# Unit lengths of a clustering stage computed inside its normalisation, and a mean over images summed chunk by chunk

## What was changed

Stage 6 gets its own ScalarE and VectorE functions for the norm. They take the length of the normed vector from the same variance, so the second pass of squares and averages is gone: the centred chunk in PSUM is multiplied once by the reciprocal deviation (into `flat`) and once by the reciprocal length (into the unit vectors). A chunk's length uses the buffer `silu`. In TensorE's order the average of chunk i stands ahead of the centring of chunk i + 2 for this stage, and a PSUM bank is free when the unit vectors have been written. The transposes wait for all eight chunks. In stage 5 the sum over images is made chunk by chunk between the norm's multiplies, and it now stands ahead of the batch-norm constants on VectorE.

```diff
@@ take_mean_off
                 pe.wait_ge(normed, ln_count[s] + CREDIT + i - 3)
+                if s == 6:
+                    pe.wait_ge(c6.unit, i - 3)
@@ variance_pe
                 pe.wait_ge(log_ready, base + i - 1)
+                if s == 6:
+                    pe.wait_ge(c6.len_in, i - 1)
@@ norm_pe
             for i in range(NCH):
+                if s == 6:
+                    variance_pe(pe, s, i)
                 if i + 2 < NCH:
                     take_mean_off(pe, s, i + 2)
-                variance_pe(pe, s, i)
+                if s != 6:
+                    variance_pe(pe, s, i)
@@ stage 5
-        def dense_feat_dve(dve, m, step):
-            norm_done(dve, m.s)
-            img = [flat[:, b * PIX:(b + 1) * PIX] for b in range(B)]
-            step(nc.vector.tensor_tensor(m.feat, img[0], img[1], ALU.add))
-            step(nc.vector.tensor_tensor(m.feat, m.feat, img[2], ALU.add))
-            step(nc.vector.tensor_tensor(m.feat, m.feat, img[3], ALU.add))
+        def norm5_dve(dve, m, step):
+            def feat_add(i):
+                part = m.feat[:, (i % CPB) * CH:(i % CPB + 1) * CH]
+                norm_done(dve, 5, i)
+                step(nc.vector.tensor_tensor(part, chunk(flat, i - CPB) if i < 2 * CPB else part, chunk(flat, i), ALU.add))
+            for i in range(NCH):
+                norm_mult(dve, 5, i)
+                if i > CPB:
+                    feat_add(i - 1)
+            feat_add(NCH - 1)
             nc.vector.tensor_scalar(m.feat, m.feat, 1.0 / B, None, ALU.mult).then_inc(m.feat_ready, 1)
@@ stage 6
+        def norm6_act(act):
+            def length_log(i):
+                nr = silu[:, i % 2]
+                act.wait_ge(c6.len_in, i + 1)
+                nc.scalar.activation(nr, nr, ACT.Ln, scale=float(C) * RAISE).then_inc(c6.len_log, 1)
+            def length_exp(i):
+                nr = silu[:, i % 2]
+                act.wait_ge(c6.len_log, i + 1)
+                nc.scalar.activation(nr, nr, ACT.Exp, scale=-0.5, bias=c6.raised[:, 0:1]).then_inc(c6.len_ready, 1)
+            nc.scalar.preload_act_table_set(LN_EXP)
+            act.wait_ge(c6.ones, 1)
+            square_act(act, 6, 0)
+            square_act(act, 6, 1)
+            for i in range(NCH):
+                log_act(act, 6, i)
+                if i + 2 < NCH:
+                    square_act(act, 6, i + 2)
+                length_log(i)
+                exp_act(act, 6, i)
+                length_exp(i)
+
+        def norm6_dve(dve):
+            loaded(dve, "vlad")
            for i in range(NCH):
                nc.vector.memset(c6.rows[i][:, :, C:C + 1], 1.0)
            nc.vector.memset(c6.raised[:], 0.5 * float(np.log(RAISE))).then_inc(c6.ones, 1)
+            def longer(i):
+                dve.wait_ge(log_ready, ln_count[6] + i + 1)
+                if i >= 2:
+                    dve.wait_ge(c6.unit, i - 1)
+                nc.vector.tensor_scalar(silu[:, i % 2], ps[4 + i % 2][:], 1e-24 * 1e-6 / C, None, ALU.max).then_inc(c6.len_in, 1)
+            for i in range(NCH):
+                if i:
+                    norm_mult(dve, 6, i - 1)
+                longer(i)
+                if i:
+                    dve.wait_ge(c6.len_ready, i)
+                    nc.vector.tensor_tensor(chunk(v6.compact, i - 1), ps[(i - 1) % 4][:], silu[:, (i - 1) % 2], ALU.mult).then_inc(c6.unit, 1)
+            norm_mult(dve, 6, NCH - 1)
            dve.wait_ge(c6.len_ready, NCH)
            nc.vector.tensor_tensor(chunk(v6.compact, NCH - 1), ps[(NCH - 1) % 4][:], silu[:, (NCH - 1) % 2], ALU.mult).then_inc(c6.unit, 1)
@@ vlad_pe
-            for i in range(NCH):
-                pe.wait_ge(c6.sq_done, i + 1)
-                if i >= 2:
-                    pe.wait_ge(c6.len_in, i - 1)
-                nc.tensor.matmul(ps[4 + i % 2][:], mean[:], squares[:, i % 2], start=True, stop=True).then_inc(c6.ss, 1)
             norm_done(pe, 6)
+            pe.wait_ge(c6.unit, NCH)
@@ vlad_act
-            for i in range(NCH):
-                norm_done(act, 6, i)
...
-                nc.scalar.activation(squares[:, i % 2], chunk(flat, i), ACT.Square).then_inc(c6.sq_done, 1)
-                if i:
-                    length(i - 1)
-            length(NCH - 1)
@@ vlad_dve
-            for i in range(NCH):
...
-                dve.wait_ge(c6.len_ready, i + 1)
-                nc.vector.tensor_tensor(chunk(v6.compact, i), chunk(flat, i), rstd[:, i % 2], ALU.mult).then_inc(c6.unit, 1)
+            norm_done(dve, 6)
```

More of the change, by code:

```diff
@@ new lines, in norm6_dve @@
+        def norm6_dve(dve):
+            loaded(dve, "vlad")
+            for i in range(NCH):
+                nc.vector.memset(c6.rows[i][:, :, C:C + 1], 1.0)
+            nc.vector.memset(c6.raised[:], 0.5 * float(np.log(RAISE))).then_inc(c6.ones, 1)
+            def longer(i):
[3 more added lines that the diff above has]
+                nc.vector.tensor_scalar(silu[:, i % 2], ps[4 + i % 2][:], 1e-24 * 1e-6 / C, None, ALU.max).then_inc(c6.len_in, 1)
+            for i in range(NCH):
+                if i:
[5 more added lines that the diff above has]
+            norm_mult(dve, 6, NCH - 1)
+            dve.wait_ge(c6.len_ready, NCH)
+            nc.vector.tensor_tensor(chunk(v6.compact, NCH - 1), ps[(NCH - 1) % 4][:], silu[:, (NCH - 1) % 2], ALU.mult).then_inc(c6.unit, 1)
@@ L1921, in vlad_act @@
                 nc.scalar.copy(v6.raw[:, u], ps[u][:]).then_inc(v6.raw_sb, 1)
-            act.wait_ge(c6.ss, NCH)
             for u in range(CPB):
@@ L1945, in vlad_dve @@
         def vlad_dve(dve, step):
-            loaded(dve, "vlad")
-            for i in range(NCH):
[L1948 to L1963, removed]
-                dve.wait_ge(c6.len_ready, i + 1)
-                nc.vector.tensor_tensor(chunk(v6.compact, i), chunk(flat, i), rstd[:, i % 2], ALU.mult).then_inc(c6.unit, 1)
+            norm_done(dve, 6)
             dve.wait_ge(c6.unit, NCH)
@@ L2244, in _ @@
             for s in range(1, last):
-                if s != 2:
+                if s == 6:
+                    norm6_act(act)
+                elif s != 2:
                     norm_act(act, s)
@@ L2288, in _ @@
             for s in range(1, last):
-                if s > 2:
+                if s == 6:
+                    norm6_dve(dve)
+                elif s == 5:
+                    norm5_dve(dve, layer[5], step)
+                elif s > 2:
                     norm_dve(dve, s)
@@ L2306, in _ @@
                         dense_setup_dve(dve, m, step)
-                        dense_feat_dve(dve, m, step)
                     gates_dve(dve, m, step)
```

## The program it belongs to

```python
# stage 5: experts with gates from the mean over the images
t = _ln_t(t)                                  # (t - mean) / sqrt(var + 1e-5)
feat = jnp.mean(x, axis=0)                    # mean of the 4 images
w = jax.nn.softmax(feat @ Wr + br, axis=-1)   # 8 gates per pixel
...
# stage 6: clustering of the pixels
v = _ln_c(x)                                  # (x - mean) / sqrt(var + 1e-6)
xn = l2norm(v, axis=1)                        # v / max(|v|, 1e-12)
sa = softmax(conv2d(xn, conv_up_w, conv_up_b, 1), axis=1)
up = einsum("nkl,ncl->nkc", sa_flat, x_flat) - sum(sa_flat)[:, :, None] * centroids
...
h = relu(conv2d(concat([v, up_map]), t1_w, t1_b, 0))
x = x + relu(conv2d(h, t2_w, t2_b, 0))
```

## The kernel as it stood

| | before |
|---|---|
| median of 3 runs | 1487.83 us (1483.11 to 1494.07) |
| the profiled execution, own time | 1489.0 us |
| its span in the trace | 1486.9 us |
| granted TensorE clock, mean | 0.866 |
| busy: TensorE, VectorE, ScalarE, GpSimd | 1171.6, 812.2, 718.9, 593.8 us |
| norm of stage 6, ScalarE: square (L241), exponential (L250), each | 0.592, 0.629 us |
| norm of stage 6, VectorE: multiply (L278), each | 0.692 us |
| unit lengths, VectorE: bound (L1955), multiply (L1965), each | 0.692, 0.683 us |
| VectorE idle before the multiplies of stage 5's norm (L278) | 11.4 us |

### One profiled run, no edit

The page is one execution under the profiler, slowest core; times in us unless marked ns, Lnnn a source line. Parts: engine busy times, 40 slices in busy tenths (PEclk is TensorE's granted clock), DMA queues, the critical chain, the costliest instruction groups (busy, mean ns, idle before and its releaser), DMA issues.

```text
span 1486.9 us, 19160 instructions
## 1 busy us (share of the span) xinstructions
PE 1171.6 (79%) x5315; PEld 730.9 (49%) x5315; DVE 812.2 (55%) x1961; ACT 718.9 (48%) x1545; POOL 593.8 (40%) x605
## 2 busy tenths in 40 slices
PE   7466667664685998977589978699997886799993
PEld 3354555444554876743334445344442345576662
DVE  2797786768666322237567735355554337443333
ACT  4454433343355443437333466565657355455543
POOL 4777777777403777750000000000000000677773
PEclk9686767866587999989799999899999896799996
DMA  7678778769411111146576400110001102111115
GB/s 209 214 231 278 234 240 280 227 206 304 150 33 45 52 49 52 50 115 179 145 171 149 98 1 0 54 61 1 0 0 71 57 1 57 40 50 50 53 49 173
DMA packets 118067, 164.58 MB, mean 111 GB/s; under 512 B 23764, under 2 KB 81256, under 8 KB 117485
## 3 DMA queue, kind: packets, MB, share of 16 engines
q0 software_dynamic: 32128, 93.24, 20.2%
q1 hardware_dynamic: 85551, 69.60, 17.1%
q10 hardware_dynamic: 288, 0.52, 0.1%
HBM read 143.68 MB, written 20.54 MB: 110 GB/s over the span
## 4 chain that ended last, share of the span: by engine, by line
PE 51%; DVE 15%; POOL 12%; issue 9%; DMA 7%; ACT 6%; SPq 0%; POOLq 0%; DVEq 0%; ACTq 0%
POOL arena L2331 8%; PE bank L816 7%; PE bank L833 5%; DVE spare L2062 4%; PE bank L1098 4%; PE bank L1108 4%; PE bank L1103 4%; PE bank L609 4%; PE bank L604 3%; PE bank L824 3%; PE bank L226 3%; PE bank L237 2%; DMA y_rows<-scaled,sparse_index 2%; POOL arena L940 2%; PE bank L1512 2%
## 5 line engine op out<-in xcount | busy, mean ns | idle before, releaser
L2331 POOL DMA_INDIRECT arena<-quad_table,index x256 | 250.2, 977 | 89.7 <-issue 74.3
L2062 DVE SCALAR_TENSOR_TENSOR spare<-arena,corner,spare 128x128 f32<-128x128 f32 x768 | 225.9, 349 | 72.6 <-ACT spare L1616 65.6
L940 POOL DMA_INDIRECT arena<-x_rows,sparse_index x142 | 137.6, 969 | 226.0 <-DVE sparse_index L796 183.3
L816 PE MATMUL bank<-wbig,arena 128*128 x426 | 170.2, 509 | 0.0
L945 POOL DMA_INDIRECT y_rows<-scaled,sparse_index x142 | 143.3, 1009 | 48.1 <-issue 38.4
L1512 PE MATMUL bank<-hid,deform_w 128*128 128x128 f32 x558 | 116.3, 395 | 42.8 <-ACT hid L1626 42.8
L1512 PEld LDWEIGHTS bank<-hid,deform_w 128*128 128x128 f32 x558 | 108.8, 300 | 52.7 <-ACT hid L1626 52.7
L833 PE MATMUL bank<-wbig,hid 128*128 (+1 forms) x994 | 134.2, 275 | 0.0
L1616 ACT ACTIVATE spare<-arena,corner 128x128 f32<-128x128 f32 x256 | 85.2, 396 | 92.1 <-DMA arena<-quad_table,index 72.3
L1506 PE MATMUL bank<-ident,spare 128*128 128x128 f32 x279 | 57.6, 339 | 90.7 <-DVE spare L2062 90.7
L833 PEld LDWEIGHTS bank<-wbig,hid 128*128 128x128 f32 (+1 forms) x994 | 122.1, 192 | 0.2 <-issue 0.2
(11 more groups left out here) (329 smaller groups left out, 2226.5 us busy)
## 6 DMA issues: line engine op xcount, KB each, us to landing
arena<-gates_dram SPq DMA_DIRECT2D x5, 2048.0 KB, 14.3
arena<-gates_dram SPq DMA_DIRECT2D x5, 1280.0 KB, 13.3
wbig<-_L_conv_embedding_inputs SPq DMA_DIRECT2D x16, 392.0 KB, 6.1
quad_table<-rowmaj SPq DMA_DIRECT2D x16, 256.0 KB, 4.4
arena<-quad_table,index POOLq DMA_INDIRECT x256, 3.8
x_rows<-rowmaj SPq DMA_DIRECT2D x16, 256.0 KB, 2.4
xpad<-y_rows SPq DMA_DIRECT2D x16, 256.0 KB, 3.4
flat<-y_rows SPq DMA_DIRECT2D x16, 256.0 KB, 4.2
```

Of the source, the lines that this page charges most:

```text
L816: mm = nc.tensor.matmul(ps[1 + 2 * part + j % 2][:, 0:wide], t_.x[:, j % 2], wbig[:, at], start=True, stop=True)
L940: nc.gpsimd.indirect_dma_start(out=t_.xin[:, j % GATHER_RING], out_offset=None, in_=m.x_rows, in_offset=row).then_inc(t_.gathered[j % GATH ...
L2062: ins = nc.vector.scalar_tensor_tensor(dst, src, w, dst, ALU.mult, ALU.add)
L2331: nc.gpsimd.indirect_dma_start(out=quads(u, k), out_offset=None, in_=d.table[t // IT], in_offset=row).then_inc(d.gathered[u][k // 3], 16)
```

## Expected

The prediction took the chain of waits through stages 5 and 6 as the bound, with ScalarE bounding stage 6's pass. Its sum was 1487.8 - 5.0 (stage 5) - 6.7 (stage 6) = 1476 us, between 1468 and 1484 us.

## Measured

Change in run time: -0.59%.

| | before | after |
|---|---|---|
| median | 1486.98 us (20 runs) | 1477.79 us (20 runs) |
| ratio after / before, 95% interval | | 0.9941 (0.9925 to 0.9957) |
| span of the profiled execution | 1486.9 us | 1472.7 us |
| busy: TensorE, VectorE, ScalarE | 1171.6, 812.2, 718.9 us | 1149.5, 810.6, 714.0 us |
| granted TensorE clock, mean | 0.866 | 0.876 |

The kernel is faster by 9.2 us by the medians, 0.6%, and the interval lies clear of 1. One of the 20 executions after took 3927.32 us; it is counted in the median but not in the ratio, and all others lie between 1473.60 and 1485.74 us. The two profiled spans differ by 14.2 us, more than the kernels do, so they must be cut into stretches before they are compared.

What follows compares the result with a forecast made beforehand.

Steps and rivals of the forecast that it cites:

- Stage 5: 5.0 us forecast: Stage 5, norm to router: averaging over images by chunk lets the router start near 945.0 us instead of 949.99, 5 us gained.
- Stage 6, per chunk: Stage 6's single pass: ScalarE's five instructions, 3.25 us end to end less some overlap, bound it at 3.1 us per chunk.
- Stage 6, the start: Stage 6's first logarithm starts near 1126.2 us, because memsets now come first.
- The sum: Stage 6: first logarithm, eight chunks 24.8 us, last multiply 0.7 us, pass end about 1151.5 us, then transposes 4.85 us.
- The transposes: Stage 6, before the convolution: all eight transposed chunks wait for the pass's end, then take 4.85 us as before.
- stage 6's forecast of 6.7 us: Stage 6, up to the convolution: it starts at 1156.4 us instead of 1163.05 us, 6.7 us gained.
- The way to the other side: Stage 6's loop: ScalarE and VectorE waits reach 5 us a chunk, the pass takes 40 us, kernel ends near 1492 us.

## Afterwards

### Why the prediction was right, with terms that missed

The forecast was 1476 us between 1468 and 1484 us, with the likeliest outcome within 1% of before; the measured median was 1477.79 us against 1486.98 us, ratio 0.9941 (0.9925 to 0.9957). The forecast was a gain of 11.7 us from a base of 1487.8 us; the medians give 9.2 us from 1486.98 us, so a base 0.8 us too high hid a part of the miss. The main cause of the gain is that two stretches on the critical path got shorter: stage 5's way from the norm to the router by 4.2 us, because the sum over the images is made inside the norm and ahead of the batch-norm constants, and stage 6's norm and unit lengths by 3.3 us up to the convolution, because one pass over the eight chunks takes the place of two, with about 1 us more behind it. Run apart, the first alone gave the ratio 0.998 (0.9963 to 0.9997), the second alone 0.9957 (0.994 to 0.9974); their product is 0.9937.

**Stage 5: 5.0 us forecast, 4.2 us measured.** The step was that the additions fit into VectorE's idle time in the norm and only one addition and the scaling stay behind the last multiply. In the trace two additions and the scaling do. That is the order of the code: chunk 6's addition is issued behind chunk 7's multiply, and chunk 7's addition behind that, so the step miscounted; the addition too many costs 0.61 us. The other 0.3 us is that VectorE's 11.4 us idle time is spread over the norm, while the last multiplies come close together and now alternate with additions (0.69 and 0.61 us): the last multiply starts 13.5 us after the first instead of 13.3 us. Idle time of a stage is not idle time at its end. About half of the 4.2 us comes from the batch-norm constants: before, 2.1 us lay between the end of the last multiply and the first addition (945.55 us), in which VectorE waited for ScalarE's table load and made the constants, and the chain after has nothing of it. The two halves were not run apart. That the router's earlier start would be kept through the experts held: that stretch, 172.5 us long, stayed within 0.6 us.

**Stage 6, per chunk: 3.1 us forecast, 3.09 us measured, with half the right reason.** The forecast named ScalarE as the bound, at 3.25 us for five instructions end to end less a little overlap. In fact their starts lie only 0.5 to 0.6 us apart where nothing is waited for, and ScalarE alone needs 2.67 us: that was measured with the lower bound on VectorE taken out. The other 0.4 us is ScalarE waiting for that bound, which takes 0.69 us between the two logarithms and is only partly hidden by the next square. So the forecast had ScalarE's own part 0.4 us too long and its wait at nothing; that the two errors cancel to 0.01 us is luck. The Trainium skill, "ScalarE: Activation LUTs", What ACT_TABLE_LOAD costs, states 186 ns and 0.833 ns an element for an activation with immediate operands, 93 ns more for a bias read from memory, and about 93 ns of overlap between neighbours. The trace agrees: 613 and 706 ns for the exponential without and with such a bias on 512 elements, and starts 0.53 us apart from the length logarithm to the exponential (1119.93 and 1120.46 us).

**Stage 6, the start: 0.2 us forecast, 2.1 us measured.** The sum put the first logarithm 3.7 us after the last expert matmul (3.5 us before); it came after 5.6 us. The forecast saw that the memsets now come first, but not what stands ahead of them in VectorE's queue: the last additions of stage 5 to the residual, which end 3.6 us after that matmul. ScalarE sat idle for 2.5 us at its first square. With the wait moved to the first instruction that reads the constant, the pass ended 2.9 us earlier and the convolution came 2.1 us earlier.

**The transposes: 4.85 us carried over, 5.86 us measured.** The forecast took their duration from a stretch with a granted clock of 0.79. Now TensorE has had no matmul for 7.7 us when they start (before, the idle times between the averages ahead of them were about 1 us or less), and the granted clock there is 0.62, mostly the lower of the two levels, 1.2 GHz instead of 2.4. With ScalarE's wait for the memsets moved back it was 0.54 and they took 6.64 us. The Trainium skill, "TensorE: Matmul & The Clock Gate", The HAM clock gate, says that the throttled state is the default and that activity releases it; the trace after agrees: the granted clock was 0.50 at the end of the 7.7 us without a matmul and 1.00 in the convolution. The start and the transposes account for 2.9 of the 3.4 us by which stage 6's forecast of 6.7 us was too high. Of the rest, 0.2 us is a slip of the sum (its terms add up to 1151.7 us for the end of the pass, where it has 1151.5 us), and 0.25 us lies between the last multiply and the first transpose. Behind the convolution 0.9 us came back, which the sum did not have: four unchanged matmuls ran at a granted clock of 1.00 instead of 0.79. No run shows why the higher clock came sooner there. With stage 5's shortfall, the forecast of 11.7 us became about 9.

**The way to the other side did not come, but it was near.** It was that the waits add up to 5 us a chunk, TensorE idles into its lower clock, and the kernel ends near 1492 us. The new place of the averages is what prevents it. With the averages back behind the centrings four chunks took 4.8 to 5.9 us each, the granted clock was 0.64 from there to the transposes, the convolution came 9.7 us later, and the kernel took 1488.22 us, ratio 1.0006 (0.9984 to 1.0029): no gain left. The forecast gave the order no term at all; the runs show that the single pass pays only with it.

What stays open: the separate run of stage 6 has its middle at 6.4 us and shows 4.7 us in its two stretches, and the interval, 3.9 to 8.9 us, can't tell whether the rest is real. Each time by stretch comes from one trace of its kernel.

### What to carry to other kernels

When two passes are merged, draw the loop from the release of a buffer to its next release through every engine in its fixed order of instructions; where another chunk's matmul stands in it, exchange the two before judging the merge. Count idle time where it lies, not as a sum, and ask for each moved semaphore what stands ahead of it in its engine's queue. And cut the spans of two traces into stretches of changed and unchanged code: here 4.8 us of a 14.2 us difference lay ahead of the first changed instruction.

### What the hardware showed that was not expected

A loop of waits over three engines (TensorE, ScalarE, VectorE) lost 5 us to the clock: its links at full clock add up to 4.1 us a chunk (expected before the run), and with the averages back behind the centrings it ran at 4.8 to 5.9 us, with the average's matmul pair at 1.54 us instead of 0.87 us and the granted clock at 0.64. Neighbouring ScalarE instructions overlap enough that five of 0.59 to 0.71 us (3.2 us end to end) need 2.67 us. In the very run that reached 2.67 us, the one without the lower bound, their recorded durations are longer, 0.63 to 0.80 us (3.6 us end to end): the duration of a row is not what the instruction costs the engine, and the distance of the starts is. And a gain of about 1 us turned up in unchanged matmuls 26 us behind the convolution's start: four of them took 4.60 us before and 4.58 us with stage 5 changed alone (granted clock 0.79 in both), and 3.63 to 4.07 us (0.90 to 1.00) in the five traces with stage 6's single pass. Even with the averages back behind the centrings, where the pass was longer than before, they took 3.92 us, so the length of the pass does not set this; what does stays open.
